# Attention and expert mixture on eight cores: three staged blocks against one TensorE stream with the expert tiles inside the attention

## The diff under test

The kernel is written anew as one block. V and the transposed xn stay in SBUF as bf16. In place of Q and K there is M = Wq^T Wk, and Q' = M^T xn is scored against xn itself; bq and bk enter through two small products. Scores are copied by ScalarE into a ring of 20 slots of 512 columns; VectorE keeps a running maximum over a query block and subtracts the row maximum in the ring; the exponential is taken in place, and GpSimd sums P over the keys (`psum`). The gate's scores are products of x with gate rows on VectorE (six experts) and GpSimd with a sum on ScalarE (two at a time), for four experts beside M and Q' and for four at the loop's start. Routing is computed in steps 87 to 94 of the loop, the expert weights are cast to bf16 in DRAM during it, and 39 tiles of 128 tokens, each with its own expert's weights gathered from DRAM (two gathers of 1 MB), are multiplied inside the attention, one every 3.75 steps from step 108 on; the products are scattered with an addition into the output. A step holds two key tiles; there are 256 steps, with scores running 20 steps ahead of P V. The scratch for software DMA descriptors is set to 4096 bytes.

The core of the diff (the rest is set-up, the routing arithmetic and the old blocks, all removed):

```diff
-                        mm = t_.matmul(pL[q][:, 0:1],
-                                       pt_buf[:, (KJ % 4) * 256 + q * 128:
-                                              (KJ % 4) * 256 + (q + 1) * 128],
-                                       ones_s[:, 0:1],
-                                       start=(j == 0), stop=(j == NKT - 1))
...
+S = 4096
+D = 1024
+E = 8
+NT = S // 128
+NB = S // 256
+NP = 16 * NB
+LEAD = 20
+NX = 39
+C0 = 108
+G0 = -12
+R0 = 87
+def e0(n):
+    return C0 + (15 * n) // 4
+T_AT = {e0(n): n for n in range(NX)}
+H0_AT = {e0(n) + 1: n for n in range(NX)}
+H1_AT = {e0(n) + 2: n for n in range(NX)}
+LAST = max(NP, e0(NX - 1) + 6)
+def sub_step(b, k):
+    return 16 * b + (-3, -2, -1)[k] if k < 3 else 16 * b + 2 * k - 5
+SUB_AT = {sub_step(b, k): 8 * b + k for b in range(NB) for k in range(8)}
...
+    g.wait_ge(v_g1c, 2)
+    for i in range(NT):
+        p = i % 2
+        g.wait_ge(ld_px[p], 16 * (i // 2 + 1))
+        for k in range(2):
+            if 2 * i + k >= 2:
+                g.wait_ge(a_pa, 2 * i + k - 1)
+            g.tensor_tensor(prod1[:, k * D:(k + 1) * D], px[:, p * D:(p + 1) * D],
+                            G1[:, (3 + k) * D:(4 + k) * D],
+                            op=Alu.mult).then_inc(p_pp, 1)
...
+    def psum(G):
+        g.wait_ge(a_P, G + 1)
+        o = 1024 * ((2 * G) % LEAD)
+        P0, P1 = ringP[:, o:o + 512], ringP[:, o + 1024:o + 1536]
+        if G % 8 == 0:
+            if G >= 8:
+                g.wait_ge(t_l, G // 8)
+            g.tensor_tensor(acc[:], P0, P1, op=Alu.add).then_inc(p_sum, 1)
+        else:
+            g.drain()
+            g.tensor_tensor(acc[:], acc[:], P0, op=Alu.add)
+            g.drain()
+            g.tensor_tensor(acc[:], acc[:], P1, op=Alu.add).then_inc(p_sum, 1)
+        if G % 8 == 7:
+            g.drain()
+            g.tensor_tensor(acc[:, 0:256], acc[:, 0:256], acc[:, 256:512],
+                            op=Alu.add).then_inc(p_fold, 1)
+    added = 0
+    scattered = 0
+    def add_out(b, q):
+        g.wait_ge(st_y, 16 * scattered) if scattered else None
+        src = stag[:, q * D:(q + 1) * D]
+        i = 2 * b + q
+        g.dma_start(out_h[i * 128:(i + 1) * 128, :], src,
+                    accum_op=Alu.add).then_inc(st_out, 16)
+    def gather_w(n, h):
+        if n >= 1:
+            g.wait_ge(t_H, 2 * (n - 1) + h + 1)
+        g.indirect_dma_start(
+            We[:, h * 4096:(h + 1) * 4096], None,
+            s_W, bass.IndirectOffsetOnAxis(widx[:, 2 * n + h:2 * n + h + 1], 0)
+        ).then_inc(ld_w[h], 16)
...
+    for c in range(-LEAD, LAST + 1):
+        if (c + 1) % 2 == 0 and 0 <= c + 1 < NP:
+            psum((c + 1) // 2)
+        if c % 16 == 0 and 16 <= c <= NP:
+            b = c // 16 - 1
+            for p in range(2):
+                g.wait_ge(st_base[p], 16 * (b + 1))
+            g.wait_ge(a_O, b + 1)
+            add_out(b, 0)
+            g.wait_ge(v_O, b + 1)
+            add_out(b, 1)
+            added += 2
...
+        if c - 1 in T_AT and T_AT[c - 1] + 2 < NX:
+            gather_x(T_AT[c - 1] + 2)
+        if c - 1 in H0_AT and H0_AT[c - 1] + 1 < NX:
+            gather_w(H0_AT[c - 1] + 1, 0)
+        if c - 1 in H1_AT:
+            n = H1_AT[c - 1]
+            if n + 1 < NX:
+                gather_w(n + 1, 1)
+            g.wait_ge(a_y, 2 * n + 2)
+            g.wait_ge(st_out, 16 * added)
+            g.indirect_dma_start(
+                out_h, bass.IndirectOffsetOnAxis(perm[:, n:n + 1], 0),
+                ye[:], None, compute_op=Alu.add).then_inc(st_y, 16)
+            scattered += 1
+    g.wait_ge(st_out, 32 * NB)
...
+        unit(G1, 1, i, logit[:, 8 * i:8 * i + 1])
+        unit(G1, 2, i, logit[:, 8 * i + 1:8 * i + 2])
+        unit(G1, 0, i, cq[:, i:i + 1])
+        v.drain()
+        v.sem_inc(v_pd, 1)
...
+    def runmax(j):
+        k = j % 16
+        b = j // 16
+        v.wait_ge(a_S, j + 1)
+        if k == 1:
+            if b >= 1:
+                v.wait_ge(t_mT, b)
+            v.tensor_tensor(run[:], slot(j - 1), slot(j), op=Alu.max)
+        if k > 1:
+            v.drain()
+            v.tensor_tensor(run[:], run[:], slot(j), op=Alu.max)
+        if k == 15:
+            v.drain()
+            v.tensor_tensor(run[:, 0:256], run[:, 0:256], run[:, 256:512],
...
+    def sub(G):
+        if G % 8 == 0:
+            v.wait_ge(t_mB, G // 8 + 1)
+        o = 512 * ((2 * G) % LEAD)
+        s4 = ring[:, o:o + 1024].rearrange("p (t q) -> p t q", t=4)
+        v.tensor_tensor(s4, s4, pM[:, 256:512].unsqueeze(1).to_broadcast([128, 4, 256]),
+                        op=Alu.subtract).then_inc(v_sub, 1)
...
+    def gsum1(i):
+        for k in range(2):
+            a.wait_ge(p_pp, 2 * i + k + 1)
+            pr = prod1[:, k * D:(k + 1) * D]
+            a.activation(pr, pr, Act.Identity, bias=ZERO, scale=1.0,
+                         accum_out=logit[:, 8 * i + 2 + k:8 * i + 3 + k])
+            a.drain()
+            a.sem_inc(a_pa, 1)
...
+        j = c + LEAD
+        if j < NP:
+            a.wait_ge(t_S, j + 1)
+            if c >= 0:
+                a.wait_ge(p_sum, c // 2 + 1)
...
+            a.copy(slot(j), pS[:, (j % 2) * 512:(j % 2 + 1) * 512]).then_inc(a_S, 1)
...
+        if c - 1 in SUB_AT:
+            G = SUB_AT[c - 1]
+            a.wait_ge(v_sub, G + 1)
+            o = 512 * ((2 * G) % LEAD)
+            src = ring[:, o:o + 1024].rearrange("p (a s) -> p a s", a=2)
+            dst = ringP[:, 2 * o:2 * o + 2048].rearrange(
+                "p (a s) -> p a s", a=2)[:, :, 0:512]
+            a.activation(dst, src, Act.Exp, bias=ZERO,
+                         scale=1.0 / 32.0).then_inc(a_P, 1)
...
+        if c in H0_AT:
+            n = H0_AT[c]
+            a.wait_ge(t_H, 2 * n + 1)
+            if n >= 1:
+                a.wait_ge(st_y, 16 * n)
+            a.copy(ye[:, 0:512], pE[:]).then_inc(a_y, 1)
...
+    t.wait_ge(a_M, 8)
+    for k in range(64):
+        gq, j = divmod(k, 8)
+        if k >= 6:
+            t.wait_ge(a_Q, k - 5)
+        for dc in range(8):
+            mm = t.matmul(bank[k % 6], Mt[:, dc * D + j * 128:dc * D + (j + 1) * 128],
+                          xnT4[:, 4 * gq:4 * gq + 4, dc, :],
+                          start=(dc == 0), stop=(dc == 7))
+        mm.then_inc(t_Q, 1)
+    def scores(j):
+        b, k = divmod(j, 16)
+        if j == 0:
+            t.wait_ge(a_Q, 60)
+        if j >= 2:
+            t.wait_ge(a_S, j - 1)
+        if k == 0 and b >= 2:
+            t.wait_ge(ld_Qb[b % 2], 16 * (b // 2))
+        for kt in range(2):
+            o = (j % 2) * 512 + kt * 256
+            for dc in range(8):
+                mm = t.matmul(pS[:, o:o + 256], xnT4[:, 2 * k + kt, dc, :],
+                              Qb4[:, b % 2, dc, :], start=(dc == 0), stop=(dc == 7))
+        mm.then_inc(t_S, 1)
+    def pv(c):
+        b, k = divmod(c, 16)
+        if k % 2 == 0:
+            t.wait_ge(a_P, c // 2 + 1)
+        if k == 0:
+            t.wait_ge(a_O, b) if b else t.wait_ge(a_Q, 64)
+            t.wait_ge(v_O, b) if b else None
+        for kt in range(2):
+            for q in range(2):
+                for h in range(2):
+                    mm = t.matmul(pO[q][:, h * 512:(h + 1) * 512], ptile(c, kt, q),
+                                  V3[:, 2 * k + kt, h * 512:(h + 1) * 512],
+                                  start=(k + kt == 0), stop=(k == 15 and kt == 1))
+            if k == 15 and kt == 0:
+                t.wait_ge(p_fold, b + 1)
+                if b + 1 < NB:
+                    t.wait_ge(v_sub, 8 * b + 10)
+                for q in range(2):
+                    lm = t.matmul(pM[:, q:q + 1], acc[:, q * 128:(q + 1) * 128],
+                                  one_f[:], start=True, stop=True)
+                lm.then_inc(t_l, 1)
+        mm.then_inc(t_PV, 1)
+    for c in range(-LEAD, LAST + 1):
+        if 0 <= c < NP:
+            pv(c)
+        if c + LEAD < NP:
+            scores(c + LEAD)
...
+        if c in T_AT:
+            n = T_AT[c]
+            t.wait_ge(ld_xg[n % 2], 16 * (n // 2 + 1))
+            t.wait_ge(a_y, 2 * n) if n else t.wait_ge(v_perm, 1)
+            for dc in range(8):
+                tr = t.transpose(pEb[:, dc * 128:(dc + 1) * 128],
+                                 xg[:, (n % 2) * D + dc * 128:
+                                    (n % 2) * D + (dc + 1) * 128], identb[:])
+            tr.then_inc(t_xT, 1)
+        def expert(n, h):
+            t.wait_ge(ld_w[h], 16 * (n + 1))
+            t.wait_ge(a_xT, n + 1) if h == 0 else t.wait_ge(a_y, 2 * n + 1)
+            for dc in range(8):
+                mm = t.matmul(pE[:], xgT[:, dc * 128:(dc + 1) * 128],
+                              We[:, h * 4096 + dc * 512:h * 4096 + (dc + 1) * 512],
+                              start=(dc == 0), stop=(dc == 7))
+            mm.then_inc(t_H, 1)
+        if c in H0_AT:
+            expert(H0_AT[c], 0)
+        if c in H1_AT:
+            expert(H1_AT[c], 1)
+    return nc
```

(144 more changed lines are left out.)

1550 lines of the change are left out of this document (704 added, 846 removed).

## The computation

```python
xn = _layernorm(x)                      # x is (8, 4096, 1024) f32
Q = xn @ Wq.T + bq                      # K, V likewise
attn = softmax(Q @ K.T / 32)            # per sequence, 4096 x 4096
chosen = argmax(xn @ gate_w.T)          # one of 8 experts per token
x = x + attn @ V + xn + expert_w[chosen] @ xn
```

## Baseline

| | |
|---|---|
| time, median of 3 (lowest, highest) | 2366.08 us (2363.24, 2371.06) |
| span of the profiled execution (slowest core) | 2378.3 us |
| spans of the 8 cores | 2346.1 to 2378.3 us |
| PE busy | 1694.3 us (71%) |
| ACT, DVE, POOL busy | 652.6, 382.6, 190.6 us |
| moved by DMA | 269.19 MB, mean 113 GB/s |
| chain that ended last | PE 47%, DMA 17% of the span |

### One profiled run, no edit

The page is one execution under the profiler, slowest core; times in us unless marked ns, Lnnn a source line. Parts: engine busy times, 40 slices in busy tenths (PEclk is TensorE's granted clock), DMA queues, the critical chain, the costliest instruction groups (busy, mean ns, idle before and its releaser), DMA issues.

```text
span 2378.3 us, 28351 instructions; the slowest of 8 cores (2346.1 to 2378.3 us)
## 1 busy us (share of the span) xinstructions
PE 1694.3 (71%) x10675; PEld 969.9 (41%) x10675; DVE 382.6 (16%) x668; ACT 652.6 (27%) x995; POOL 190.6 (8%) x259
## 2 busy tenths in 40 slices
PE   0677777778770999999999999999420757777200
PEld 0333333233330666666666666666200423333000
DVE  1334333333320000000000000000320000000122
ACT  2332323232200333333333333333100534444100
POOL 3000000000000000000000000000043222231210
PEclk9988888889795999999999999999755878888655
DMA  9433223312219122212221121110008688888799
GB/s 209 103 124 124 71 102 124 116 49 97 82 62 324 37 69 76 67 65 73 74 77 66 63 63 63 63 63 19 22 1 70 162 175 169 177 175 161 249 321 321
DMA packets 110678, 269.19 MB, mean 113 GB/s; under 512 B 14761, under 2 KB 47785, under 8 KB 108361
## 3 DMA queue, kind: packets, MB, share of 16 engines
q1 hardware_dynamic: 77122, 164.51, 20.4%
q0 software_dynamic: 28816, 86.08, 18.9%
q10 hardware_dynamic: 4608, 16.78, 1.7%
HBM read 172.87 MB, written 117.52 MB: 122 GB/s over the span
## 4 chain that ended last, share of the span: by engine, by line
PE 47%; DMA 17%; POOL 2%; issue 1%; DVE 1%; SPq 1%; ACT 0%; DVEq 0%; POOLq 0%; ACTq 0%
PE pS L620 19%; PE pO L635 19%; PE pC L923 7%; DMA xg<-s_xnb,perm_u 6%; DMA yg<-s_yp,slot_u 6%; DMA qt_buf<-s_QT 2%; POOL s_perm L763 1%; DMA s_perm<-iotat_s,slot_u 1%; POOL wE L770 1%; PE pCt L906 1%; DMA s_yp<-y_sb 1%; PE pC L888 1%; DVE incl L808 0%; SPq L547 0%; DMA pp_sb<-s_perm 0%
## 5 line engine op out<-in xcount | busy, mean ns | idle before, releaser
L620 PE MATMUL pS<-qt_buf,KT_res 128*128 128x256 bf16 x4096 | 525.4, 272 | 63.5 <-DMA qt_buf<-s_QT 63.1
L635 PE MATMUL pO<-V_res,pt_buf 128*128 128x512 bf16 x2048 | 531.9, 378 | 0.0
L656 ACT ACTIVATE pt_buf<-pS,consts 128x256 bf16<-128x256 f32 x512 | 289.4, 565 | 624.1 <-PE pS L620 624.1
L620 PEld LDWEIGHTS pS<-qt_buf,KT_res 128*128 128x128 bf16 x4096 | 362.9, 97 | 162.4 <-issue 67.6
L923 PE MATMUL pC<-wE,xgT 128*128 128x512 bf16 x1024 | 246.5, 397 | 5.5 <-ACT xgT L850 5.5
L635 PEld LDWEIGHTS pO<-V_res,pt_buf 128*128 128x128 bf16 x2048 | 159.3, 97 | 78.0 <-issue 0.2
L488 PE MATMUL pV<-wv_b,xnT_b 128*128 128x512 bf16 x512 | 133.8, 421 | 53.1 <-DVE vt_sb L308 53.1
L641 PE MATMUL pL<-ones_s,pt_buf 128*128 128x1 bf16 x1024 | 169.9, 166 | 0.0
L475 PE MATMUL pQK<-xnT_b,wk_b 128*128 128x512 bf16 x512 | 129.4, 415 | 36.4 <-DVE kt_sb L282 36.4
L923 PEld LDWEIGHTS pC<-wE,xgT 128*128 128x128 bf16 x1024 | 101.6, 102 | 123.3 <-issue 25.7
L641 PEld LDWEIGHTS pL<-ones_s,pt_buf 128*128 128x128 bf16 x1024 | 98.6, 96 | 121.4
(11 more groups left out here) (76 smaller groups left out, 906.3 us busy)
## 6 DMA issues: line engine op xcount, KB each, us to landing
s_yp<-y_sb SPq DMA_DIRECT2D x64, 512.0 KB
xwin<-x POOLq DMA_DIRECT2D x32, 512.0 KB, 8.0
s_xpn<-xnwin SPq DMA_DIRECT2D x32, 512.0 KB, 6.9
xpn_buf<-s_xpn SPq DMA_DIRECT2D x32, 512.0 KB, 7.0
xw_buf<-x SPq DMA_DIRECT2D x32, 512.0 KB, 7.7
s_pB<-xpn_buf SPq DMA_DIRECT2D x32, 512.0 KB, 3.6
wE<-ewT POOLq DMA_DIRECT2D x64, 256.0 KB
fb<-s_pB SPq DMA_DIRECT2D x32, 512.0 KB, 12.4
```

Of the source, the lines that this page charges most:

```text
L620: mm = t_.matmul(pS[k % 2][:, 0:256], KT_res[:, ec * S + k * 128: ec * S + (k + 1) * 128], qt_buf[:, par * 2048 + ec * 256: par * 2048 + ( ...
L635: t_.matmul(pO[2 * q + h][:, 0:512], pt_buf[:, (KJ % 4) * 256 + q * 128: (KJ % 4) * 256 + (q + 1) * 128], V_res[:, j * D + h * 512: j * D ...
L656: s_.activation(pt_buf[:, (K % 4) * 256:(K % 4) * 256 + 256], pS[k % 2][:, 0:256], Act.Exp, bias=cc(C_NEG8), scale=cc(C_1_32)).then_inc(b_ ...
```

## Timing with the edit

The kernel now needs 18.2% less time.

| | before | after |
|---|---|---|
| time, median | 2368.57 us (2363.24 to 2377.96) | 1937.32 us (1930.67 to 1949.45) |
| span of the profiled execution | 2378.3 us | 1931.5 us |
| PE busy | 1694.3 us | 1478.3 us |
| PE idle in the span | 684 us | 453 us |

The ratio is 0.8179, with a 95% interval of 0.8144 to 0.8215. The forecast was 1510 us (1420 to 1670); the kernel is faster by 431 us and is 427 us slower than forecast.

The account below looks back on a forecast made before the run. The prediction took TensorE's work, done in one order, as the bound: 326 us ahead of the loop, 1080 us in it and a 15 us tail make 1421 us; with 90 us for waits it forecast 1510 us, range 1420 to 1670 us.

Parts of the forecast that it names:

- TensorE's work: Whole kernel: TensorE does everything in one order, 326 us ahead of the loop, 1080 us in it, 15 us tail: 1421 us.
- The loop's part: Attention loop: 512 key tiles at 1.80 us make 920 us, 39 expert tiles at 4.1 us make 160 us.
- 4.1 / 3.75: Steps with experts: an expert tile costs TensorE 4.1 us and comes once every 3.75 steps.
- 90 us for waits: Whole kernel: an allowance of 90 us for waits, added to the 1421 us of TensorE's work.
- GpSimd's order: Loop: GpSimd's sums, without a row, stand in one order with gathers, scatters and their waits, one step ahead of slot reuse.
- The rival: Loop: GpSimd's order paces every step at 8 us instead of 3.6 to 4.7, giving 2389 us; slower had chance 0.03.
- 326 us ahead of the loop's work: Ahead of the loop: 1168 matmuls of 512 columns 286 us, 256 transposes 20 us, first loads 20 us.
- both fit: ScalarE needs at most 1.6 us of a 3.6 us step; VectorE's 96 products beside M and Q take some 115 us.
- The clock: TensorE's granted clock: 0.87 ahead of the loop, from the old projection stage, and 0.95 in the loop, from the old attention.

## Afterwards

### Why the prediction was right in direction and wrong in size

The main cause of the gain: the new kernel is 431 us faster because the expert stage, the reload of K and V and the last pass of gathers no longer stand behind the attention, and because TensorE has less to multiply. TensorE's busy time fell by 216 us (1694 to 1478), of which 170 us were the products against ones that summed P before, and its idle time by 231 us (684 to 453). Of the 684 us, 64 lay in the reload of K and V and 328 behind the attention, in the expert block. This is read from the two traces; no run takes these causes apart.

The main cause of the miss: the sum of P on GpSimd begins each addition with a drain, and that drain holds until the software DMAs issued before it have landed. With waits on semaphores in place of these drains alone the kernel took 1696.8 us, 240 us less; that is 240 of the 427 us by which the kernel is slower than forecast. The second is that GpSimd's gate products beside M and Q' hold up Q': without them and their sums alone it took 1832.6 us, 105 us less.

The steps of the prediction:

- *It adds up TensorE's work and gets 1421 us.* The loop's part was right where TensorE was let run. A step with experts was put at 3.6 us and a share of 4.1 / 3.75, together 4.7 us. With the drains gone steps 108 to 235, which still hold scores, measured 596 / 128 = 4.65 us, with TensorE busy for 573 of 585 us. In the kernel as changed the steps from 108 on took 6.0 us each.
- *It adds 90 us for waits.* This is the term that failed: the time is 516 us over the sum of 1421. In the trace TensorE was idle for 453 us, and busy for 57 us more than the sum. The prediction did name GpSimd's order, with its sums, gathers and scatters, as the one without a row, and gave it nothing but a share of the 90 us. The sums themselves are short: an addition of 512 columns takes 1.2 us, and two of them fall in two steps. What stood in front of them was the drains' wait, 588 us in all, 6.5 us for each of the 90 that followed a DMA. ScalarE waited 426 us for the sums before it could fill a ring slot again, and 185 us for an expert's scatter to land, and TensorE waited for ScalarE.
- *The rival had GpSimd's order pace every step at 8 us.* The place was the right one, but no drain was named, and the steps went about a third of the way there: 4.8 and 6.0 us in place of 3.6 and 4.7. That the time, 1937 us, lies halfway between the forecast and the rival's 2389 us is chance, for a quarter of the miss comes from Q', which the rival leaves out.
- *It puts 326 us ahead of the loop's work.* The scores started at 433 us. V and M ended near 215 us; Q' started at 233 and took 198 us, where without the gate products its 512 matmuls took 114. ScalarE, which empties Q' out of PSUM, sums two GpSimd products a tile in the same order; each of these took 3.15 us, and ScalarE waited 112 us for them. Without them the scores started at 330 us, which is what the forecast had.
- *It gives VectorE 1.2 us for a product, so that "both fit".* A product measured 2.03 us in the mean, with a shortest of 1.28; with GpSimd's 64 products gone the mean fell to 1.42. The duration of a row where VectorE ran alone was used for one that shares its time with GpSimd. The Trainium skill, SBUF — State Buffer, section "SBUF: two separate sides", says that a VectorE operation with two SBUF inputs and a GpSimd operation that reads SBUF take one port pair by turns, each for its whole instruction. The trace agrees in direction: VectorE's running maximum takes 0.69 us alone, up to 1.7 us beside GpSimd additions and up to 2.7 us beside a GpSimd product. But where both engines' products ran side by side, one started on each every 3.3 us, less than the 1.28 + 2.35 = 3.63 us of the two alone.
- *The clock was taken from the old stages, 0.87 and 0.95.* In the expert steps it was 0.93 with TensorE busy for 616 of 757 us, and 0.99 to 1.00 once it was busy nearly throughout; in Q' it rose from 0.84 to 1.00 in the same way. So a part of both gains is clock.

With both causes taken away the kernel took 1578.6 us (one run), inside the range forecast; but it leaves two of the eight gate scores out, so it does not show that the kernel can reach that with all its work. It is 157 us over the sum of TensorE's work, where 90 were allowed. The first 108 steps hold 105 us of that: they took 494 us, 4.6 us each, where the sum had 3.6 us each, 389 us. Leaving out GpSimd's product in them as well gave 4.4 us a step and 1564.6 us, and VectorE's three products besides, 3.9 us a step and 1507.7 us. So VectorE's products are the largest part of what holds these steps that a run shows. That the reload of x through two buffers holds the last 0.4 us is what the waits suggest; it was not tested apart.

### What to carry to other kernels

On the engine that issues software DMAs, order dependent operations by semaphores that they raise themselves and not by a drain: here the drain waited for the DMAs too. When work is handed to an idle engine, look at what else stands in that engine's order between the handed work and whoever waits for it; and where VectorE and GpSimd will run side by side, take the duration of an operation from rows where they do. An idle time put down to "issue" in front of an instruction with a drain before it was here the wait of the drain, and the drain's own records show it. Idle time counts only where something waits for it: 221 us of GpSimd's stood in the first part of the loop, and that part gained 27 us when the drains were gone.

### What the runs showed of the hardware

- A drain on GpSimd held the next addition until the DMAs issued from GpSimd had landed: in 88 of 90 cases it began 0.2 to 0.5 us after the last landing, which was 4.6 us after the start of a gather of 256 KB and 10.9 us after that of a scatter. An addition without a drain started 0.01 us after the end of a gather's record. The Trainium skill, Perfetto Trace Analysis, section "DMA Instruction — SWDGE (GPSIMD)" under "Per-engine timelines", describes the end shown for such a DMA as that of writing its descriptors, not of the data's move; the trace agrees, with 0.96 us shown for a gather of weights and 6.8 us from its start to its landing in the median.
- A GpSimd product of 1024 f32 columns took 2.35 us at its shortest and 3.15 us in the mean beside VectorE; VectorE's product took 1.28 us at its shortest and most often 3.0 to 3.2 us beside it.
- TensorE's granted clock in the same expert steps rose from 0.93 to 0.99 when its gaps were gone, and to 1.00 with the gate products gone as well.
